# Attention weights of a linear-attention block: fp32 transposes with the hi and lo split behind them, in place of a split ahead of fp16 transposes

## The diff under test

After the change TensorE transposes the scaled rows in fp32 (4 transposes into one bank in place of 8 fp16 ones), ScalarE copies the bank twice, once rounded to fp16 as hi straight into `attw` and once in fp32 into `wT_f`, and GpSimd subtracts hi from the fp32 copy and writes lo straight into `attw`. The transposes wait for the scaled rows and for the copies of the pair before; VectorE waits with the rows of a new pair for the transposes that free their buffer (before: for the lo half); `attention_out` waits for GpSimd's lo (before: for ScalarE's copy). In GpSimd's queue `weight_lower` moves from the head of a round to behind `weight_float` (in round 1 it stays near the head, and pair 0 is handled in round 3 ahead of pair 1). The buffers `w2` go.

```diff
--- before.py
+++ after.py
@@ -158,7 +158,7 @@
         k_row = work[:, 2:4, :].rearrange("p a t -> p (a t)")
         qsum = [sb(f"qsum{i}", [P, 2 * TC]) for i in range(2)]
         qrec = [sb(f"qrec{i}", [P, 2 * TC]) for i in range(2)]
-        w2 = [sb(f"w2{i}", [P, 2, T], F16) for i in range(2)]
+        wT_f = [sb(f"wT_f{i}", [P, T]) for i in range(2)]
         wk_flat = wk_s[:, :, :, :].rearrange("p s c n -> p (s c n)").bitcast(F32)
         relu0 = [wk_flat[:, T * i:T * (i + 1)] for i in range(2)]
         sum_f = [wk_flat[:, T * (2 + i):T * (3 + i)] for i in range(2)]
@@ -187,7 +187,7 @@
         rows_dram = nc.dram_tensor("rows_scratch", (B, 3, D), F32, kind="Internal").ap()
 
         bank = [ctx.enter_context(nc.psum_tensor(f"bank{i}", [P, 512], F32)) for i in range(8)]
-        tr16 = bank[3][:, :].bitcast(F16).rearrange("p (s t) -> p s t", s=2)
+        tr_w = bank[3]
 
         s_small = sem("small_loaded")
         s_wk = sem("wk_loaded")
@@ -281,9 +281,8 @@
         s_qs = sem("query_sums")
         s_qr = sem("query_rec")
         s_wf = sem("weights_float")
-        s_wh = sem("weights_hi")
-        s_wl = sem("weights_lo")
         s_wt = sem("weights_tr")
+        s_wc = sem("weights_copied")
         s_w = sem("attw_ready")
         s_xr = sem("x_rest_ready")
         s_y = sem("y_mm")
@@ -492,8 +491,8 @@
                                    ALU.mult).then_inc(s_wf, 1)
 
             def weight_lower(m, p):
-                pool.wait_ge(s_wh, m + 1)
-                lower(w2[p % 2][:, LO, :], qk[p % 2], w2[p % 2][:, HI, :]).then_inc(s_wl, 1)
+                pool.wait_ge(s_wc, m + 1)
+                lower(attw[:, LO, p, :], wT_f[p % 2][:, :], attw[:, HI, p, :]).then_inc(s_w, 1)
 
             def unit(j, u):
 
@@ -513,13 +512,14 @@
                 for s in range(PR):
                     m = 8 * i + s
                     units = ffn_units(s, wrap, late)
-                    if live(s, 2, att, wrap) and s > 0:
-                        weight_lower(m - 2, (s - 2) % PR)
+                    ready = [lag for lag in finished(s) if live(s, lag, att, wrap)]
                     if wrap and s == 1:
                         x_plus_row(i, 0)
                     for back, u in units[0]:
                         unit(i - back, u)
-                    if live(s, 2, att, wrap) and s == 0:
+                    if len(ready) == 2:
+                        weight_lower(m - 3, 0)
+                    if ready and s == 1:
                         weight_lower(m - 2, (s - 2) % PR)
                     if wrap and s == 3:
                         ln_power(B + i - 1)
@@ -532,6 +532,8 @@
                         unit(i - back, u)
                     if live(s, 1, att, wrap):
                         weight_float(m - 1, (s - 1) % PR)
+                    if ready and s != 1:
+                        weight_lower(m - 2, (s - 2) % PR)
                     for back, u in units[2]:
                         unit(i - back, u)
                     for q in ({0: (0,), 1: (1, 2), 2: (3,)}.get(s, ()) if not wrap else ()):
@@ -757,12 +759,11 @@
                 op.then_inc(s_g, 1)
 
             def weight_transposes(m, p, first):
-                pe.wait_ge(s_wl, m + 1)
+                pe.wait_ge(s_wf, m + 1)
                 if not first:
-                    pe.wait_ge(s_w, m)
-                for part in range(2):
-                    for j in range(TC):
-                        op = pe.transpose(tr16[:, part, j * P:(j + 1) * P], w2[p % 2][:, part, j * P:(j + 1) * P], ident16[:, :])
+                    pe.wait_ge(s_wc, m)
+                for j in range(TC):
+                    op = pe.transpose(tr_w[:, j * P:(j + 1) * P], qk[p % 2][:, j * P:(j + 1) * P], ident[:, :])
                 op.then_inc(s_wt, 1)
 
             def lora_in(i, att):
@@ -1058,15 +1059,12 @@
                 act.wait_ge(s_out, 16 * (j + 1))
                 act.activation(o_s[:, 2:4, :], x1[:, 2:4, :], ACT.Copy).then_inc(s_oc, 1)
 
-            def weights_hi(m, p, early):
-                act.wait_ge(s_wf, m + 1)
+            def weights_copy(m, p, early):
+                act.wait_ge(s_wt, m + 1)
+                act.activation(attw[:, HI, p, :], tr_w[:, :], ACT.Copy)
                 if not early:
-                    act.wait_ge(s_wt, m - 1)
-                act.activation(w2[p % 2][:, HI, :], qk[p % 2], ACT.Copy).then_inc(s_wh, 1)
-
-            def weights_copy(m, p):
-                act.wait_ge(s_wt, m + 1)
-                act.activation(attw[:, :, p, :], tr16, ACT.Copy).then_inc(s_w, 1)
+                    act.wait_ge(s_w, m - 1)
+                act.activation(wT_f[p % 2][:, :], tr_w[:, :], ACT.Copy).then_inc(s_wc, 1)
 
             def g_hi(i, p):
                 act.wait_ge(s_g, 4 * i + p // 2 + 1)
@@ -1094,8 +1092,6 @@
                         for half in range(2):
                             act.wait_ge(s_kr, 2 * i + half + 1)
                             act.activation(k_row[:, 512 * half:512 * (half + 1)], bank[K_BANKS[half]][:, :], ACT.Copy).then_inc(s_krc, 1)
-                    if live(s, 2, att, wrap):
-                        weights_hi(m - 2, (s - 2) % PR, early=not wrap and s < 4)
                     if att and s == 4:
                         projection(n, s, QUERY_BANKS, early=False)
                     if wrap and s == 4:
@@ -1106,9 +1102,9 @@
                         h_copy(B + i - 1, 1, h2, bank[H2_BANKS[1]])
                     if len(ready) == 2:
                         act.wait_ge(s_y, 2 * i) if wrap else act.wait_ge(s_kl, 4 * B)
-                        weights_copy(m - 3, 0)
+                        weights_copy(m - 3, 0, early=not wrap)
                     if s == 1 and ready:
-                        weights_copy(m - 2, (s - 2) % PR)
+                        weights_copy(m - 2, (s - 2) % PR, early=False)
                     if att and s not in UNITS and s != 4:
                         projection(n, s, QUERY_BANKS, early=False)
                     if live(s, 1, att, wrap) and s != 4:
@@ -1121,7 +1117,7 @@
                     for back, u in units[1]:
                         unit(i + 1 - back, u, spare=not att and back == 1)
                     if ready and s != 1:
-                        weights_copy(m - 2, (s - 2) % PR)
+                        weights_copy(m - 2, (s - 2) % PR, early=not wrap and s < 4)
                     for back, u in units[2]:
                         unit(i + 1 - back, u, spare=not att and back == 1)
                     if not wrap:
@@ -1400,7 +1396,7 @@
                 if p == 0:
                     dve.wait_ge(s_krc, 2 * i + 2)
                 if not early:
-                    dve.wait_ge(s_wl, m - 1)
+                    dve.wait_ge(s_wt, m - 1)
                 dve.scalar_tensor_tensor(out=qk[p % 2].rearrange("p (a b) -> p a b", b=P), in0=qexp[p % 2][:, :, :], scalar=EPS,
                                          in1=k_row[:, p * P:(p + 1) * P].unsqueeze(1).to_broadcast([P, TC, P]), op0=ALU.add, op1=ALU.mult).then_inc(s_qk, 1)
                 dve.wait_ge(s_qk, m + 1)
```

## The program it belongs to

```python
def softmax_kernel(data, P, is_query):
    dn = data.shape[-1] ** (-0.25)
    dd = jnp.einsum('bhnd,md->bhnm', dn * data, P)
    diag = (jnp.sum(data * data, axis=-1) * 0.5 * dn * dn)[..., None]
    mx = jnp.max(dd, axis=-1, keepdims=True) if is_query else jnp.max(dd)
    return ratio * (jnp.exp(dd - diag - mx) + EPS)

qp = softmax_kernel(q, P, is_query=True)
kp = softmax_kernel(k, P, is_query=False)
k_cumsum = kp.sum(axis=-2)
D_inv = 1.0 / jnp.einsum('bhnm,bhm->bhn', qp, k_cumsum)
ctx = jnp.einsum('bhnm,bhne->bhme', kp, v)
out = jnp.einsum('bhme,bhnm,bhn->bhne', ctx, qp, D_inv)
out = out.transpose(0, 2, 1, 3).reshape(b, n, H * DH)
return out @ Wo + bo
...
h = _layernorm(x, axis=-1) * (1 + ca) + sa
x = x + ga * _L0_attn_ref(h, ...)
h = _layernorm(x, axis=-1) * (1 + cb) + sb
x = x + gb * _L0_ffn_ref(h, ...)
```

## Where the time went without the edit

| | before |
|---|---|
| median of 3 runs | 1054.25 us (1049.4 to 1059.76) |
| profiled execution, own time | 1057.16 us |
| its span | 1055.0 us |
| granted TensorE clock, mean | 0.954 |
| TensorE matmul (PE) | 886.2 us busy, 84% |
| TensorE weight load (PEld) | 567.9 us busy, 54% |
| VectorE (DVE) | 656.4 us busy, 62% |
| ScalarE (ACT) | 542.1 us busy, 51% |
| GpSimd (POOL) | 487.5 us busy, 46% |

### Profiler output for the unedited kernel

The page is one execution under the profiler, slowest core; times in us unless marked ns, Lnnn a source line. Parts: engine busy times, 40 slices in busy tenths (PEclk is TensorE's granted clock), DMA queues, the critical chain, the costliest instruction groups (busy, mean ns, idle before and its releaser), DMA issues.

```text
span 1055.0 us, 18696 instructions
## 1 busy us (share of the span) xinstructions
PE 886.2 (84%) x6824; PEld 567.9 (54%) x6824; DVE 656.4 (62%) x1367; ACT 542.1 (51%) x877; POOL 487.5 (46%) x408
## 2 busy tenths in 40 slices
PE   4577988989988975987988988998988998998777
PEld 4233544545455452665566476475575575674544
DVE  3547355253543524578779769778777778787533
ACT  3444535354353435443865655845846747647422
POOL 3325234142341415435566475664664755755613
PEclk9798999999999986898999999999999999999899
DMA  6600000000000000010000000001001000001000
GB/s 240 183 2 20 2 21 1 20 20 0 20 0 0 1 1 1 1 36 32 1 2 31 27 0 30 25 0 41 14 2 52 0 30 25 0 30 25 1 25 21
DMA packets 11719, 25.83 MB, mean 24 GB/s; under 512 B 2050, under 2 KB 6154, under 8 KB 11682
## 3 DMA queue, kind: packets, MB, share of 16 engines
q1 hardware_dynamic: 11682, 25.34, 7.3%
HBM read 21.12 MB, written 4.22 MB: 24 GB/s over the span
## 4 chain that ended last, share of the span: by engine, by line
issue 25%; PE 24%; DVE 22%; POOL 14%; ACT 10%; DMA 1%; SPq 1%; POOLq 0%; DVEq 0%; ACTq 0%
POOL kexp L428 5%; PE bank L571 4%; PE bank L603 3%; POOL wkp_s L428 3%; PE bank L816 3%; POOL work L491 3%; PE bank L832 3%; DVE work L1404 2%; DVE stats L1152 2%; PE bank L625 2%; DVE qsum L1407 2%; PE bank L562 2%; PE bank L775 2%; ACT wkp_s L957 1%; POOL w L428 1%
## 5 line engine op out<-in xcount | busy, mean ns | idle before, releaser
L428 POOL TENSOR_TENSOR wkp_s<-sq_f,wkp_s 128x512 f16<-128x512 f32 x64 | 87.2, 1362 | 93.1 <-DVE wkp_s L1196 93.1
L428 POOL TENSOR_TENSOR w<-work,w 128x512 f16<-128x512 f32 x64 | 77.6, 1213 | 86.7 <-ACT w L1065 86.7
L1206 DVE TENSOR_REDUCE kdg<-sq_f 128x8 f32<-128x512 f32 x64 | 43.7, 683 | 109.3 <-ACT sq_f L966 109.1
L571 PE MATMUL bank<-wk_s,hT 128*128 128x512 f16 x384 | 96.6, 389 | 10.0 <-ACT sq_f L966 5.4
L603 PE MATMUL bank<-kexp,xhat 128*128 128x512 f16 x384 | 91.8, 390 | 11.0 <-POOL kexp L428 11.0
L562 PE MATMUL bank<-hT,wq_s 128*128 (+1 forms) x384 | 99.5, 398 | 0.0
L832 PE MATMUL bank<-featT,scores 128*128 128x256 f16 x768 | 87.7, 273 | 9.6 <-ACT scores L1069 8.9
L796 PE MATMUL bank<-xhat,wi_s 128*128 128x512 f16 x384 | 93.3, 379 | 2.4 <-DVE z_s L1513 1.4
L816 PE MATMUL bank<-wo_s,kexp 128*128 128x256 f16 x768 | 89.6, 275 | 5.9 <-DVE wk_s L1447 4.1
L571 PE MATMUL bank<-wkp_s,hT 128*128 128x512 f16 x384 | 94.5, 382 | 0.0
L428 POOL TENSOR_TENSOR kexp<-scores,kexp 128x1024 f16<-128x1024 f32 x32 | 68.0, 2142 | 52.1 <-issue 42.8
(11 more groups left out here) (166 smaller groups left out, 1844.4 us busy)
## 6 DMA issues: line engine op xcount, KB each, us to landing
x_in<-in_L_attn_x SPq DMA_DIRECT2D x16, 512.0 KB, 3.4
out_x<-xhat SPq DMA_DIRECT2D x8, 512.0 KB
row_a<-rows_scratch SPq DMA_DIRECT2D x8, 256.0 KB, 3.5
hT<-in_wmod SPq DMA_DIRECT2D x1, 1536.0 KB, 7.9
hT<-in_wk_t SPq DMA_DIRECT2D x1, 1024.0 KB, 9.2
featT<-in_L_attn_Wk SPq DMA_DIRECT2D x1, 1024.0 KB, 11.0
kexp<-in_L_attn_Wq SPq DMA_DIRECT2D x1, 1024.0 KB, 11.7
kexp<-in_wi_t SPq DMA_DIRECT2D x1, 1024.0 KB, 13.2
```

The lines of the kernel that those rows point to most:

```text
L428: return pool.tensor_tensor(out, value, hi, ALU.subtract)
L571: op = pe.matmul(dst[:, :], hT[:, b, st, c, j * P:(j + 1) * P], w[:, mv, c, half * T:(half + 1) * T], start=(a == 0 and c == 0), stop=(a = ...
L1206: dve.tensor_reduce(kdg[s % 2][:, :], heads(sq_f[s % 2][:, :]), AX.X, ALU.add).then_inc(s_kdg, 1)
```

## Forecast, written ahead of the run

TensorE was taken to set the attention loop's pace; -24 - 2 - 3 + 14 = -15 us, taken as -12 us because some freed time turns into other waits, gave 1042 us, range 1025 to 1063.

## Measured

New time over old: 1.0137, so slower.

The changed kernel took 1069.43 us (median of 4 runs, 1065.02 to 1070.05) beside 1053.43 us of the kernel before: ratio 1.0137, 95% interval 1.008 to 1.0195. Measured again on another occasion with more runs it took 1066.57 us against 1059.8 us: ratio 1.0061, interval 1.0024 to 1.0098. The change makes the kernel slower, by 1.4% in the small measurement and 0.6% in the larger one.

A forecast was written before the change was run, and what follows sets the result against it.

The forecast's parts named there:

- the first one: Attention loop: TensorE sets the pace, its queue in order and nearly always busy; short waits inside it stretch an iteration.
- 24 us of gain: TensorE's transposes, idle 24.1 us from 480 us on until GpSimd wrote the lo half: nearly all of it goes.
- The term for the end of the weights: Round 1, pair 7: two copies, then GpSimd's subtraction, lengthen TensorE's wait by some 1.4 us; with pair 6's lo, +14 us.
- The 0.4 us that the prediction put on the lo of pair 6: Late in GpSimd's queue, the lo half of pair 6 may hold the first 21 products for 0.4 us more.
- the 2 us that were to be saved: TensorE's four fp32 transposes take 0.57 us a pair against 0.61 for eight fp16 ones: 2 us less over 64 pairs.
- the prediction took 3 us: ScalarE's two copies replace rounding and copy: 0.47 us less a pair, 30 us of work, an estimated 3 us reaching the path.
- The strongest counter-case: Transposes' wait only moves to VectorE's and GpSimd's chain, the 14 us at the weights' end stay: 1068 us; slower given 0.22.

## Looking back

### Why the prediction was wrong

The prediction was 1042 us, with 1025 to 1063 us as its range; the kernel took 1069.43 us beside 1053.43 us, and 1066.57 us beside 1059.8 us when measured again.

Three words are used below. VectorE's row products are the one instruction per pair of heads that makes the rows of attention weights; an interval is the time from the start of those of one pair to those of the next, eight of them to an iteration; a slow stretch is a group of products that TensorE ran in part at 1.2 GHz, in place of 2.4. Intervals at full clock are those of iterations without a slow stretch.

**The step that failed is the first one: that TensorE sets the pace, so that a wait taken out of its queue shortens the loop.** It put 24 us of gain on the transposes' wait for GpSimd. That wait did vanish, to the last microsecond, and six of TensorE's other waits grew by 29.7 us together: for the lo of the attention weights (7.8 to 16.9 us, before it was for ScalarE's copy), for the normalised rows (5.1 to 10.1), for the lo of the squares (5.1 to 9.4), for the projections' lo (4.7 to 9.3), for the FFN's lo (1.7 to 6.3) and for VectorE's FFN sums (1.0 to 3.1). A round is a ring of handovers: TensorE's scores, VectorE's maximum and shift, ScalarE's exponential, VectorE's products and row sums, GpSimd's scaling. Each engine handles its part in order, and in most rounds the way through VectorE's instructions and their handovers is the tight part of the ring. Of the eight intervals at full clock only one got shorter with the change, by 0.13 us. Two runs show the same from both sides. With 2.46 us of products moved from round 2 into TensorE's wait of round 1, that wait was gone and all eight intervals of the changed kernel stayed to 0.01 us. With one small VectorE instruction left out (0.17 to 0.29 us a pair), seven of them shrank, and the iteration went from 75.0 to 73.0 us, though TensorE's 2.4 us wait was still there.

TensorE's 84% of busy time misled: the list of its waits tells where it stood, not what the loop would gain if it did not stand there. The one place where the change shortened the loop by more is the first attention iteration, which has no FFN in it: from its first to its last row products it went from 71.0 to 66.0 us, once, and the interval behind it grew from 8.73 to 10.23 us.

**Main cause of the slower kernel.** Each later iteration lost 1.3 us at full clock, 73.6 to 75.0 us, and nearly all of it comes from GpSimd's subtraction, which the change moved behind GpSimd's scaling: there it holds VectorE up in round 3 and comes late for TensorE in round 1.
- 0.83 us: GpSimd's subtraction moved from the head of round 3 to right behind its scaling, and there it runs against VectorE's four normalising instructions. One of them takes 0.40 us alone; before, one of the four took 1.14 us beside GpSimd's scaling; now two take 1.13 and 1.24 us, the second beside the subtraction, and the four together 2.94 in place of 2.11 us. The interval around them went from 6.79 to 7.62 us. With GpSimd made to wait until they are done, they took 2.11 us and the interval 6.79 us again, both in the changed kernel and in the one with the products moved. The Trainium skill, "SBUF — State Buffer", section "SBUF: two separate sides", says that VectorE in a two-port mode and GpSimd take turns at a shared port pair, for a whole instruction each; the trace agrees, as each of the two delays, 0.73 and 0.84 us, is less than the length of one GpSimd instruction (1.20 us), of which a part had passed. Which mode the four instructions run in no run here shows.
- 0.53 us: in the interval from pair 7 to pair 0 of the next iteration, 9.78 to 10.31 us. The first 21 products of round 1 began 4.33 us after the row products of pair 7, against 3.88 before. 0.25 us of that is TensorE's own delay, from FFN products that waited for GpSimd, which now makes a lo of the weights ahead of theirs; 0.20 us is a wait for the lo of pair 6, which GpSimd now makes behind its scaling of pair 7. Either alone leaves more than half of the loss. With GpSimd's work exchanged so that the FFN products had no wait, the 21 products still began after 4.34 us, for the lo of pair 6, and the interval stayed at 10.31 us; with the small VectorE instruction ahead of the scaling left out the wait for that lo went, they began after 4.12 us, and the interval was 10.09 us. Some 0.06 us lies between the transposes of pair 7 and the next row products, where ScalarE makes its two copies; no run took it apart.
- 0.11 us: in the next interval, 6.95 to 7.06 us. The kernel before with only TensorE's wait at the end of the weights lengthened to 2.3 us shows the same 7.06 us.
- The 0.13 us of the one shorter interval go off.

Over seven iterations that is 9 us, less 5 us of the first iteration, plus some 1.3 us behind the last, where the wait for the lo of pair 7 is fully paid: 5 to 6 us, beside 6.8 us in the larger measurement. The 16.0 us of the smaller one are not explained by it, and what made the rest of them stays open.

**The term for the end of the weights.** +14 us were put on it, 1.8 us an iteration. The wait itself came as forecast: 1.12 to 2.41 us. But it was not paid in that form. The kernel before with just that wait lengthened to 2.3 us took 1070.87 us beside 1059.8 us, and yet at full clock it made the wait up in the next rounds to 0.11 us. What it paid was a lower clock behind the wait, 1.7 us in 4 of 7 iterations, and in 4 of 7 (1 of 7 before) 0.9 us where VectorE's row products of pair 5 took 1.68 us in place of 0.68, beside a GpSimd instruction that began together with them. The 0.4 us that the prediction put on the lo of pair 6 is the part that came at full clock, in a wait of 0.20 us and a TensorE that was late by 0.25 us.

**The clock, which the prediction left out.** In the profile of the kernel before, a round-1 wait of 1.12 us was followed by full speed in all 7 iterations, one of 2.3 or 2.4 us by a stretch partly at 1.2 GHz in 2 to 5 of 7 iterations (27 products in 4.6 to 4.8 us instead of 3.1 us), in five kernels. In the profiled pair the slow stretches number three on either side, so they are not the cause of the difference there. In the experiments they are as large as what was looked for: filling the wait with products brought the time from 1066.57 to 1059.7 us with the loop at full clock unchanged, and holding GpSimd back until VectorE had normalised brought nothing in time (1070.4 us), with 7 slow stretches against 3. Both edits together gave 1059.67 us, with 4 slow stretches in another place, behind a wait of 1.20 us. What the hold costs in time therefore stays open to that extent: its 0.83 us an iteration is shown in the intervals, not in a resolved difference of times.

**What held.** Four fp32 transposes cost TensorE no more than eight fp16 ones, 0.61 us a pair both; the 2 us that were to be saved by them did not come. ScalarE's two copies take 1.2 us in place of 0.63 + 1.02 us, and its busy time fell by 28 us, as forecast; no interval shows a gain from it, where the prediction took 3 us. The strongest counter-case, that the wait would only move while the new cost stays, at 1068 us, is what happened in outline, with a cost behind it that is in the main another: 0.83 us an iteration are the hold on VectorE, which stands in no term of the prediction.

### What to carry to other kernels

Before a wait of the busiest engine is booked as gain, take the start times of one instruction that every round has, and see by an experiment whether the interval between them answers to that wait: fill the wait with work, or shorten an instruction of another engine. The wait of an engine that is fed by a slower ring comes back at the next handover. When work moves on GpSimd, look at what VectorE runs in the new place: the same subtraction did not touch the four normalising instructions from its old place, and cost them 0.83 us in its new one. And when kernels differ by less than one per cent, compare iterations at the same granted clock, and count the slow stretches apart.

### What the runs showed of the hardware

A TensorE wait of 2.3 to 2.4 us ahead of a dense group of products was followed by 1.2 GHz for part of it in 2 to 5 of 7 iterations of the same loop; a wait of 1.12 us in the same place was not, in the 7 iterations of one profile, but in round 4 a wait of 1.20 us was, in 0 to 4 of 7. Which iterations are hit differs between kernels that differ little: the changed kernel had 3 slow stretches and 7 with GpSimd held back; with the products moved it had none, and 4 with both edits.

VectorE and GpSimd held each other up by most of an instruction, and which of the two was held could change: where VectorE's row products (0.68 us) and a GpSimd subtraction (1.15 us) began within 0.02 us of each other, the first took 1.68 us in one iteration, and the second 1.72 us in another.

An fp32 transpose of 128 columns kept TensorE busy for 0.15 us, twice the 0.077 us of an fp16 one.
